# One stage out of two: embedding and retention setup streamed by groups of four token tiles

### What does this kernel compute?

```python
def _ngram_embed(byte_sequence, table, n):      # n = 2, 3, 4; polynomial hash modulo 25000
    ids = _ngram_hash_ids(byte_sequence, n)     # h = (h * 64 + byte) % 25000, n times
    emb = table[ids]
    return zeros.at[:, n // 2:n // 2 + emb.shape[1]].set(emb)
h = concatenate([_ngram_embed(x, t, n) for t, n in ...], -1) @ proj_w.T + proj_b    # 2 x 1024 x 128
X = layernorm(h)
Q = xpos(X @ W_Q, False); K = xpos(X @ W_K, True); V = X @ W_V      # 8 heads of 16
p = softmax(Q @ K.T) * gamma ** abs(n - m)
Yn = group_norm(p @ V) * gn_weight + gn_bias
G = X @ W_G
h = h + (G * sigmoid(G) * Yn) @ W_O
...  # then experts, attention and a latent attention follow, each on layernorm(h)
```

### What was edited?

Embed and retention become one function, `front`, with one set of semaphores, so that the barrier between them is gone. The hashes of three lengths are computed two columns side by side, in three pushes of eight operations where there were five of ten; the ids of each length are given out as soon as they are there. The gathers have a semaphore per tile; only the four tiles at the sequence ends (`edge`) are masked. Normalisation, projections, rotation and splitting run per group of four tiles; Q and K tables of xpos are both resident. The distances and the clearing of `vz` move from GpSimd to VectorE, and so do the subtractions of groups 0 and 1. Head loads of batch 0 wait for 12 parts and those of batch 1 for 24. The gate is kept raw in the setup; its swish becomes gate * (1 + tanh(gate / 2)) with the factor 0.5 in a later copy, the tanh on ScalarE inside the loop. Below, the removed lines are left out, as the functions before are shown above.

```diff
-def retention(nc, io, keep):
+def front(nc, io, keep):
...
-        xpos, full = (shared[:, i].rearrange("p (a s) -> p a s", a=a) for i, a in ((0, 2), (1, 4)))
+        full = room[:, 4 * BANK:8 * BANK].rearrange("p (a s) -> p a s", a=4)
+        rowsT = room[:, 0:6 * D].rearrange("p (u n d) -> p u n d", u=2, n=3)
+        rowsM = room[:, 6 * D:9 * D].rearrange("p (n d) -> p n d", n=3)
+        rotated = room[:, 3 * BANK:4 * BANK]
+        xc, sq_g = shared[:, 0, 0:2 * BANK].rearrange("p (u t d) -> p u t d", u=2, t=4), shared[:, 0, 2 * BANK:3 * BANK]
...
+        NG = NT // 4
+        edge = [t for t in range(NT) if t % TB in (0, TB - 1)]
+        part_count = lambda g, which, part: 6 * g + 2 * part + which + 1
+        group = lambda g: slice(4 * g, 4 * g + 4)
+        rest_by_pool = lambda g: g >= 2
...
+            e.dma_start(tok_i[:], io["tok"]).then_inc(tok_in, 16)
+            e.dma_start(ident[:], io["ident"]).then_inc(ident_in, 16)
+            e.dma_start(mask[:], io["tok_mask"]).then_inc(mask_in, 16)
+            e.dma_start(proj[:], io["proj_wT"]).then_inc(proj_in, 16)
+            e.dma_start(bias[:], io["proj_b"].partition_broadcast(P)).then_inc(proj_in, 16)
             for i, src in enumerate(("WQ", "WQ_rot", "WK", "WK_rot")):
                 e.dma_start(wqk[:, i], io[src]).then_inc(weights_in, 16)
             e.dma_start(wvg[:], io["WVG"]).then_inc(weights_in, 16)
+            e.dma_start(xpos[:, 0], io["xpos_q"]).then_inc(xpos_in, 16)
+            e.dma_start(xpos[:, 1], io["xpos_k"]).then_inc(xpos_in, 16)
+            e.dma_start(log_gamma[:], io["log_gamma"].partition_broadcast(P)).then_inc(consts_in, 16)
+            e.dma_start(wo[:], io["WO_0"]).then_inc(consts_in, 16)
             e.dma_start(fold[:], io["fold"]).then_inc(consts_in, 16)
             e.dma_start(gn_w[:], io["gn_w"].partition_broadcast(P)).then_inc(consts_in, 16)
             e.dma_start(gn_b[:], io["gn_b"].partition_broadcast(P)).then_inc(consts_in, 16)
             for n in range(U):
                 b, hh = n // H, n % H
+                if hh == 0:
+                    e.wait_ge(s["part_made"], START + 12 * (b + 1))
...
+            nc.gpsimd.iota(spot.bitcast(I32), [[P, ND], [1, P]], base=-(TB - 1) * P, channel_multiplier=-1).then_inc(s["iota_made"], 1)
+
+            def fetch(t, n):
+                nc.gpsimd.indirect_dma_start(
+                    out=rows[:, t, n, :], out_offset=None, in_=io[f"emb_{n + 2}"],
+                    in_offset=bass.IndirectOffsetOnAxis(ap=ids[:, n * NT + t:n * NT + t + 1], axis=0),
+                ).then_inc(gathered[t], 16)
+
+            for n in range(3):
+                e.wait_ge(s["ids_ready"], START + n + 1)
+                for t in range(2):
+                    fetch(t, n)
+            for t in range(2, NT):
+                for n in range(3):
+                    fetch(t, n)
...
+            e.wait_ge(s["vz_cleared"], START + 1)
+            e.wait_ge(s["vg_used"], START + NT // 4)
             for hh in range(H):
                 split_values(0, hh)
+            for g in range(NG):
+                if rest_by_pool(g):
+                    for part in range(2):
+                        for which in range(2):
+                            dst = full[:, g % 2 * 2 + which]
+                            e.wait_ge(s["part_made"], START + part_count(g, which, part))
+                            nc.gpsimd.tensor_tensor(dst, dst, qk_parts[:, which, part, g * BANK:(g + 1) * BANK],
+                                                    ALU.subtract).then_inc(s["rest_made1"], 1)
+            e.wait_ge(s["vg_used"], START + NT // 2)
...
+            def embed(t):
+                if t in edge:
+                    e.wait_ge(s["masked"], START + edge.index(t) + 1)
+                else:
+                    e.wait_ge(gathered[t], 48)
+                if t >= 2:
+                    e.wait_ge(s["rowsT_ready"], START + t - 1)
+                for n in range(3):
+                    mm = e.transpose(psT[:, t % 2, n * D:(n + 1) * D], rowsM[:, n, :] if t in edge else rows[:, t, n, :], ident[:])
+                mm.then_inc(s["rows_turned"], 1)
+                if t >= 4 and t % 4 == 0:
+                    e.wait_ge(s["h_ready"], START + t // 4)
+                e.wait_ge(s["rowsT_ready"], START + t + 1)
+                for n in range(3):
+                    mm = e.matmul(psO[:, 0, t % 4 * D:(t % 4 + 1) * D], rowsT[:, t % 2, n, :], proj[:, n, :], start=(n == 0), stop=(n == 2))
+                mm.then_inc(s["projected"], 1)
+
+            def project(g):
+                cols = slice(g * BANK, (g + 1) * BANK)
+                e.wait_ge(s["scaled"], START + g + 1)
+                if g >= 1:
+                    e.wait_ge(s["xT_ready"], START + g)
+                for k in range(4):
+                    mm = e.transpose(psO[:, 1, k * P:(k + 1) * P], xc[:, g % 2, k, :], ident[:])
+                mm.then_inc(s["x_turned"], 1)
+                if g >= 1:
+                    e.wait_ge(s["vg_used"], START + 2 * g)
+                    e.wait_ge(s["proj_used"], START + 2 * g)
+                e.wait_ge(s["xT_ready"], START + g + 1)
+                for which in range(2):
+                    e.matmul(psS[:, which, 0, :], wqk[:, 2 * which], xT[:, cols], start=True, stop=True)
+                    e.matmul(psS[:, which, 1, :], wqk[:, 2 * which + 1], xT[:, cols], start=True, stop=True).then_inc(s["proj_ready"], 1)
+                e.wait_ge(s["proj_used"], START + 2 * g + 1)
+                for t in range(4):
+                    mm = e.matmul(psS[:, 0, t // 2, t % 2 * 2 * D:(t % 2 + 1) * 2 * D], xT[:, (4 * g + t) * P:(4 * g + t + 1) * P], wvg[:],
+                                  start=True, stop=True)
+                    if t % 2 == 1:
+                        mm.then_inc(s["vg_ready"], 1)
+
+            e.wait_ge(ident_in, 16)
+            e.wait_ge(proj_in, 32)
+            e.wait_ge(weights_in, 80)
+            for t in range(NT):
+                embed(t)
+                if t >= 5 and t % 4 == 1:
+                    project(t // 4 - 1)
+            project(NG - 1)
+            e.wait_ge(s["proj_used"], START + 2 * NG)
+            e.wait_ge(s["vg_used"], START + 2 * NG)
+            e.wait_ge(consts_in, 80)
...
+            def embed(t):
+                e.wait_ge(s["rows_turned"], START + t + 1)
+                if t >= 2:
+                    e.wait_ge(s["projected"], START + t - 1)
+                nc.scalar.copy(rowsT[:, t % 2].rearrange("p n d -> p (n d)"), psT[:, t % 2, 0:3 * D]).then_inc(s["rowsT_ready"], 1)
+
+            def spread(g):
+                e.wait_ge(s["centred"], START + g + 1)
+                nc.scalar.activation(sq_g, xc[:, g % 2].rearrange("p t d -> p (t d)"), ACT.Square).then_inc(s["squares"], 1)
+                e.wait_ge(s["var_ready"], START + g + 1)
+                nc.scalar.activation(stat[:, 3, group(g)], stat[:, 2, group(g)], ACT.Sqrt, bias=gn_eps[:], scale=1.0 / D).then_inc(s["root_ready"], 1)
+
+            def take_x(g):
+                e.wait_ge(s["x_turned"], START + g + 1)
+                nc.scalar.copy(xT[:, g * BANK:(g + 1) * BANK], psO[:, 1, :]).then_inc(s["xT_ready"], 1)
+
+            def take_part(g, part):
+                for which in range(2):
+                    if part == 0:
+                        e.wait_ge(s["qk_made"], START + 2 * g + which + 1)
+                    else:
+                        e.wait_ge(s[f"rest_made{int(rest_by_pool(g))}"], START + 4 * (g % 2) + 2 * (part - 1) + which + 1)
+                    e.copy(qk_parts[:, which, part, g * BANK:(g + 1) * BANK], full[:, g % 2 * 2 + which]).then_inc(s["part_made"], 1)
+
+            def take_vg(g):
+                for half in range(2):
+                    tiles = slice(4 * g + 2 * half, 4 * g + 2 * half + 2)
+                    both = psS[:, 0, half, :].rearrange("p (t w d) -> p t w d", t=2, w=2)
+                    e.wait_ge(s["vg_ready"], START + 2 * g + half + 1)
+                    nc.scalar.copy(vals[:, tiles, :], both[:, :, 0, :])
+                    nc.scalar.copy(gate[:, tiles, :], both[:, :, 1, :]).then_inc(s["vg_used"], 1)
+
+            def take_group(g):
+                take_x(g)
+                if g == NG - 1:
+                    e.wait_ge(consts_in, 80)
+                    make_decay(0)
+                take_part(g, 0)
+                take_vg(g)
+
+            e.wait_ge(s["dist_ready"], START + 1)
+            for t in range(NT):
+                embed(t)
+                if t % 4 == 3:
+                    spread(t // 4)
+                if t >= 5 and t % 4 == 1:
+                    take_group(t // 4 - 1)
+                if t >= 6 and t % 4 == 2:
+                    take_part(t // 4 - 1, 1)
+                    take_part(t // 4 - 1, 2)
+            take_group(NG - 1)
+            take_part(NG - 1, 1)
+            take_part(NG - 1, 2)
...
+                    if g % 2 == 1 and at == 1:
+                        tiles = slice(g // 2 * TB, (g // 2 + 1) * TB)
```

(177 more changed lines are left out.)

14 lines of the change are left out of this document (1 added, 13 removed).

### What did one profiled run look like?

How to read it: one execution, slowest core, us unless ns; L and a number is a source line. 1 busy time by engine, 2 the same in 40 slices (tenths; PEclk the granted TensorE clock), 3 DMA queues, 4 the chain that set the end, 5 groups by cost and what they waited for, 6 DMA issues and landing times.

```text
span 3049.7 us, 44681 instructions
## 1 busy us (share of the span) xinstructions
PE 2772.8 (91%) x14652; PEld 2261.9 (74%) x14652; DVE 2311.6 (76%) x4039; ACT 1750.3 (57%) x3398; POOL 2100.1 (69%) x1520
## 2 busy tenths in 40 slices
PE   3579889696999999789999999999999999999996
PEld 2356666695888888568888888888777787788885
DVE  2579988536666666578888888888888888888885
ACT  0378987334666666435665556655555555556653
POOL 6588977104777777437777777777676777677773
PEclk9789999798999999889999999999999999999998
DMA  1111100000000000201110111101010101111100
GB/s 46 36 31 26 25 21 11 29 1 29 1 1 1 1 1 1 64 19 45 35 45 33 35 45 35 45 32 45 32 35 32 45 32 35 39 45 35 45 19 8
DMA packets 44692, 87.01 MB, mean 29 GB/s; under 512 B 10676, under 2 KB 24780, under 8 KB 43824
## 3 DMA queue, kind: packets, MB, share of 16 engines
q1 hardware_dynamic: 42928, 81.00, 8.2%
q0 software_dynamic: 1536, 3.15, 0.4%
HBM read 64.44 MB, written 1.05 MB: 21 GB/s over the span
## 4 chain that ended last, share of the span: by engine, by line
PE 46%; DVE 4%; issue 3%; POOL 2%; ACT 1%; POOLq 0%; ACTq 0%; DVEq 0%
PE lat_ps_h L2174 17%; PE lat_ps_z L2185 10%; PE lat_ps_s L2124 8%; PE lat_ps_t L2153 7%; PE lat_ps_s L2140 3%; PE lat_ps_s L2131 2%; POOL lat_zz L1801 1%; DVE latm_attT L1853 1%; DVE latm_sc L1838 1%; DVE latm_top L1833 1%; DVE latm_tot L1845 1%; DVE lat_wq_sum L1858 0%; DVE lat_share L1872 0%; PE lat_ps_s L2207 0%; POOL latm_att L1788 0%
## 5 line engine op out<-in xcount | busy, mean ns | idle before, releaser
L1788 POOL TENSOR_TENSOR latm_att<-latm_sc,latm_tot 128x500 f32<-128x500 f32 (+1 forms) x416 | 421.5, 1013 | 432.9 <-DVE latm_tot L1847 422.0
L2174 PE MATMUL lat_ps_h<-latm_attT,lat_share 125*128 125x512 f32 (+1 forms) x2472 | 681.3, 407 | 21.8 <-DVE latm_attT L1853 18.7
L1801 POOL TENSOR_TENSOR lat_zz<-lat_zz,lat_zsq 128x512 f32<-128x512 f32 x508 | 658.2, 1296 | 18.9 <-ACT lat_zsq L2031 11.5
L2024 ACT CAST latm_attT<-lat_ps_t 125x512 fp32r<-125x512 f32 (+1 forms) x512 | 301.7, 589 | 615.9 <-PE lat_ps_t L2153 615.9
L2174 PEld LDWEIGHTS lat_ps_h<-latm_attT,lat_share 125*128 125x128 f32 (+1 forms) x2472 | 459.7, 189 | 149.4 <-DVE latm_attT L1853 45.1
L2185 PE MATMUL lat_ps_z<-latm_attT,lat_vc 100*128 100x512 f32 x1536 | 482.9, 423 | 0.2 <-ACT lat_zsq L2031 0.2
L996 POOL TENSOR_SCALAR mha_probs<-mha_probs,mha_inv 128x1024 f32<-128x1024 f32 x128 | 364.7, 2850 | 112.2 <-DVE mha_inv L1217 112.2
L1853 DVE TENSOR_TENSOR latm_attT<-lat_ps_t,latm_attT 125x512 fp32r<-125x512 f32 (+1 forms) x512 | 348.1, 680 | 101.6 <-ACT latm_attT L2024 101.3
L2124 PE MATMUL lat_ps_s<-lat_wk,lat_xr 128*128 128x500 f32 (+1 forms) x1248 | 351.5, 390 | 11.4 <-PEq L97 4.8
L457 POOL TENSOR_TENSOR ret_probs<-ret_probs,ret_shared 128x1024 f32<-128x1024 f32 x128 | 306.1, 2423 | 52.3 <-ACT ret_probs L590 52.3
L2153 PEld LDWEIGHTS lat_ps_t<-ident,latm_att 128*125 128x125 f32 (+1 forms) x2048 | 283.0, 174 | 63.8 <-POOL latm_att L1788 16.7
(11 more groups left out here) (366 smaller groups left out, 4847.8 us busy)
## 6 DMA issues: line engine op xcount, KB each, us to landing
lat_w_in<-in_w_fives SPq DMA_DIRECT2D x52, 640.0 KB, 4.3
lat_wq_in<-in_wq_fives SPq DMA_DIRECT2D x52, 320.0 KB, 2.9
lat_share<-lat_share SPq DMA_DIRECT2D x200, 50.0 KB
ret_qk_head<-ret_qk_parts SPq DMA_DIRECT2D x256, 32.0 KB, 2.0
moe_w<-in_W SPq DMA_DIRECT2D x2, 1024.0 KB, 4.8
ret_shared<-in_xpos_q SPq DMA_DIRECT2D x1, 1024.0 KB, 5.3
ret_shared<-in_xpos_k SPq DMA_DIRECT2D x1, 1024.0 KB, 4.8
latw_wkv<-in_Wkv SPq DMA_DIRECT2D x1, 1024.0 KB
```

The costliest lines, as they stand in the source:

```text
L1788: nc.gpsimd.tensor_tensor(att[:, k % SLOTS].rearrange("p (j l) -> p j l", j=QH)[:, 0:n, 0:L], sc[:, u, 0:n * L].rearrange("p (j l) -> p j ...
L1801: nc.gpsimd.tensor_tensor(dst, dst, zsq[:, n % 2], ALU.add).then_inc(s["zz_added"], 1)
L2174: mm = e.matmul(ps_h[:, f, c, :], share[0:w, q % 2, w_part, cols], attT[0:w, n % 2, a_part], start=(n % NS in (0, QH) and (a_part, w_part) ...
```

### How fast was the old version?

| what | us |
|---|---|
| time before, median of 3 runs (lowest, highest) | 3074.32 (3074.07, 3085.09) |
| the profiled execution, its own time | 3051.48 |
| its span | 3049.7 |
| first gather issued, last issue ends | 14.13, 74.88 |
| the embedding's last bias addition ends | 89.99 |
| retention's first instruction | 92.83 |
| ScalarE's last cast of a part ends | 154.54 |
| first score matmul | 166.20 |
| one VectorE rotation operation, 128x512 out of PSUM | 0.69 |
| busy share of the span: PE, VectorE (DVE), ScalarE (ACT), GpSimd (POOL) | 91%, 76%, 57%, 69% |

### Faster or slower?

Change in run time: -0.46%.

| | median us | lowest to highest | runs |
|---|---|---|---|
| before | 3077.36 | 3074.07 to 3085.09 | 9 |
| after | 3062.69 | 3058.84 to 3068.71 | 9 |

The ratio is 0.9954, with a 95% interval of 0.9945 to 0.9963: 14.7 us faster, where 62 were forecast from 3074. The time lies above the stated range (2988 to 3038), and a gain of 0.46% is within 0.5%, an outcome to which the forecast gave a chance of 0.05.

A forecast was written before the change was run, and what follows sets the result against it. It took the stretch before the loop to be bound by a chain of short steps with engines in turn idle, and the loop by GpSimd's multiplications; 3074 less 64, plus 2, gave 3012 us, range 2988 to 3038.

The forecast's parts named there:

- The start of the gathers: Hash chain falls from 50 operations to 24; first gathers start near 5 us instead of 14, end near 66.
- the way to the other side: VectorE's memset and rotations double the gathers' 1.25 us; gathers end near 125, possibly 3095 us; slower given 0.03.
- The step that failed: Before the loop, groups 0 to 2 run under the gathers, leaving the last group; first score about 100 to 105.
- A second term mis-sized: the group: Before the loop, VectorE, with memset and distances first, may take 15 to 18 us per group.
- The time it was measured against: First score of before at 166.2 us, after waiting for head loads issued only once the last bf16 part is cast.
- The sum: Whole kernel: 3074 less 64 for the earlier first score, plus 2, gives 3012 us.
- the operation added there: One more 1.2 us operation in the exposed end of each batch.
- The loop is still paced by GpSimd's multiplications: Loop over score units stays paced by GpSimd's 2.43 us multiplications, ScalarE between; the tanh fits ScalarE's idle time.
- the first batch's head loads: Before the first score: head loads of the first batch no longer wait for the second batch.

### Why the forecast had the direction right and missed the size

The forecast was 3012 us; the kernel after takes 3062.69 against 3077.36. The main cause of the missing gain is that while GpSimd's indirect gathers run, TensorE completes its work late, until a few us behind the last gather. The change put three of four groups of work under just those gathers, and there little more was done than to embed and normalise group 0. With the gathers replaced by plain copies from SyncE the time was 3025.71 us, and the first score (the first matmul of the loop) came at 135.15 us instead of 172.07; with 44 gathers that nobody reads put back beside those copies the time was 3058.16 us, and the first score came at 166.14.

- **The start of the gathers.** Forecast: first issue near 5 us, end near 66. Measured: 6.99 and 78.16, later than in before (74.88, and 74.11 in its second profile). The shorter hash chain gave its 7 us, and the clearing of `vz`, moved to VectorE, took them back: beside its 6.88 us one gather took 10.38 us instead of 0.94. With the clearing on GpSimd behind the gathers the time fell to 3055.18, 7.5 us less. The forecast had this kind of contention only as the way to the other side. The Trainium skill, page "SBUF — State Buffer", section "SBUF: two separate sides", tells of DMAs issued by GpSimd that starve while VectorE runs an operation in a mode that takes the port pair they share; the 10.38 us beside the clearing (1.99 us once that was moved) fit this, but that the clearing runs in such a mode no run here shows.
- **The step that failed: that groups 0 to 2 of normalisation, rotation and splitting would run under the gathers.** In the trace after, tile 5's transposes end at 48.68 us and are copied only at 65.75, those of group 0 end at 68.78 and are copied at 84.65; the last gather was issued at 77.22. So group 0 was normalised, and not one group was projected, rotated or split under the gathers. Masking every tile through VectorE, so that TensorE touches neither rows nor semaphores of a gather, left the waits (14.21 and 21.93 us; the kernel took 3067.69). A GpSimd busy with 60 memsets beside the plain copies, instead of gathers, made none (3030.03). The Trainium skill, page "SBUF — State Buffer", section "Who interferes with whom", says that TensorE and ScalarE never wait for another engine at that memory. Here TensorE's work was 20.9 us late (54.15 to 75.05) beside gathers that had no data in common with it; whether it waits at that memory no run shows, but as a reason to expect no wait the measurement decides against it.
- **A second term mis-sized: the group.** Forecast: 15 to 18 us per group, by VectorE's work. Measured: 26.3, 26.1 and 23.3 between the copies of xT (each brings a group's turned rows, which its projections read), and with the rows brought by plain copies, free of any hold-up, 26.9, 25.9 and 22.8. From 84.65 to 110.94 us TensorE was busy for 17.14, VectorE for 11.60 and ScalarE for 7.80 us of 26.29: no engine fills the time, which is in part hand-over from engine to engine. TensorE, the busiest, was not in the forecast's term; its mean granted clock there was 0.71, and what that costs no run separates. Hence the first score at 135 us and not at 100 to 105 even with the gathers left out.
- **The time it was measured against.** The forecast took the first score of before to be at 166.20 us, from a profiled execution of 3051.48 us. In a second one, of 3075.51 us, it comes at 191.17, since before is held up by its own gathers as well (six matmuls recorded to 53.94 us let VectorE go at 75.46). The first profile's own time hinted at it: 3051.48 us against 3074 timed. Against the 166.20 that the forecast counted from, the first score came 5.9 us later and not earlier, so the direction is in part luck. What was gained lies behind the last gather: from its end to the first score before needs 117.1 us (74.11 to 191.17) and after 93.9 (78.16 to 172.07). TensorE's wait of 17.08 us for the head loads is gone; how these 23.2 us divide among that wait, the barrier and the streaming by groups no run shows.
- **The sum.** First score: 102 forecast; 33 us more with the gathers left out (135), of which 21 to 30 are the three distances between the copies of xT, 75.5 us in all instead of 45 to 54; 31 for 44 unread gathers (166); 6 for the real order with gathered rows (172.07), where the last of 48 gathers is issued 4.9 us later than the last of the 44. Against 191.17 that is 19.1 us earlier, where 64 were forecast. From the first score to the end the traces show 2882.5 us before (3073.7 - 191.17) and 2889.8 after (3061.9 - 172.07), so 7.3 go back, where the forecast had 2. Of these, 5.4 arise round the end of batch 0, where 39.31 us became 44.73: the operation added there took 1.21 us, as forecast, but the multiplication behind it 3.27 us instead of 1.22. Another 1.2 are the operation added to the exposed end of batch 1: from GpSimd's last multiplication to the last addition to h, 27.05 us became 28.24. The rest was not taken apart. The two traces thus differ by 11.8 us and the medians by 14.7; the profiled executions lie 1.9 us below the median of before and 1.1 above that of after.
- **What held.** The loop is still paced by GpSimd's multiplications (2.42 us each before, 2.43 after); the barrier is gone, the first batch's head loads are off the path, and the first score no longer waits for them (TensorE is idle 2.56 us before it, where it was idle 17.08).

### What carries over to other kernels?

Before work of TensorE is put under gathers that GpSimd issues, look in a trace whether it completes there: compare the end of its records with the start of what they release. Where a profiled execution is 25 us off the timed median, profile again before anything is summed from it. And cost a streamed stage by one group's whole way from engine to engine, not by the busy time of one of them.

### What was unexpected in the hardware?

TensorE is held up by running gathers with no data in common: with 44 gathers that nobody reads, ScalarE got transposes recorded to 54.15 us at 75.05. In the four kernels that gather into the rows they use, it went on 2 to 8 us behind the issue of the last gather. In the changed kernel and its variants the first three or four tiles still went through at their usual pace (four of after, to 37 us); in the second profile of before the first projections, recorded to 34.50, were already released late, at 36.24. Why it starts then, why the hold-up was missing in one profiled execution of before (3051.48 us, with the same gathers), and by what path it acts stays open. As much DMA traffic from another queue does not do it: from 122.9 to 143.2 us of after, SyncE's head loads moved 44 GB/s (51 in 36 to 81 us, under the gathers), and the copy of xT at 137.04 came 0.03 us behind its transposes. Loading of TensorE's code is not it either: from 45 to 85 us every packet in the trace of after is one of the gathers'.

The granted clock is printed as 1.00 in the stretch of the hold-up, in both profiles of before and in after, but that value is not the level at which TensorE ran. Two matmuls took 2.08 us at 85.29, where 1.00 is printed, and 2.05 us at 111.67, where it is 0.50, but 1.02 us at 88.76. In the stretch itself six projection matmuls took 1.49 us in the profile without the hold-up and 1.48 in the one with it, so by these records the level was the same. The Trainium skill, page "TensorE: Matmul & The Clock Gate", section "Seeing it yourself", warns that trace records of the clock were found unreliable; these rows agree, as far as the printed value goes.
